# Aggregation loops by pairs of chunks in place of quads, with one one-hot buffer of each kind

## The edit

The walk goes by pairs (2 chunks, 128 in all): the table and the release counts are kept by pairs, and each turn of the loop handles one pair. `row_oh` and `row_w` have one buffer each. `g_hi` and `g_lo` keep four. VectorE writes `g_lo` ahead of `row_oh`, and its waits on `split_used` and `plain_used` ask for the visit just before in place of the one before that. The rest of the diff is names.

```diff
@@ -115,11 +115,11 @@
         lanes = route_r[:, EC:EC + TOPK * P].rearrange("p (k n) -> p k n", k=TOPK)
         ends = sb("ends", [P, 2, TILES], fp32)
         ends_i = sb("ends_i", [P, TILES], i32)
-        quad_tab = sb("quad_tab", [P, TILES + 1], i32)
-        quad_free = sb("quad_free", [1, QUADS], i32)
+        pair_tab = sb("pair_tab", [P, TILES + 1], i32)
+        pair_free = sb("pair_free", [1, PAIRS], i32)
         free_f = sb("free_f", [P, 1], fp32)
-        row_oh = sb("row_oh", [P, 2, P], f32r)
-        row_w = sb("row_w", [P, 2, P], fp32)
+        row_oh = sb("row_oh", [P, P], f32r)
+        row_w = sb("row_w", [P, P], fp32)
 
         scratch = sb("scratch", [P, 8, EC], fp32)
         src_i, dst_i, block_i = (scratch[:, j].bitcast(i32) for j in range(3))
@@ -341,14 +341,14 @@
             sp.dma_start(scattered.rearrange("p h n f -> p h (n f)"),
                          sort_dram.rearrange("(h t n) f -> t h (n f)", h=2, t=P)).then_inc(table_in, 16)
 
-            sp.wait_ge(quads_known, 1)
+            sp.wait_ge(pairs_known, 1)
 
             def pair_landed(i, j):
                 sp.wait_ge(gathered[j], (16 * PAIR) * i + 16 * PAIR)
                 sp.sem_inc(landed, 1)
 
             def quad_released(q):
-                used = sp.value_load(quad_free[0:1, q:q + 1], min_val=4, max_val=2 * (QUADS + TILES + 1))
+                used = sp.value_load(pair_free[0:1, 2 * q + 1:2 * q + 2], min_val=4, max_val=PAIRS + TILES + 2)
                 sp.wait_ge(plain_used, used)
                 sp.sem_inc(freed, 1)
 
@@ -656,21 +656,20 @@
                         precede(b - 1)
 
             def aggregate(b):
-                first = pe.value_load(quad_tab[0:1, bass.ds(b, 1)], min_val=0, max_val=QUADS - 1)
-                last = pe.value_load(quad_tab[0:1, bass.ds(b + 1, 1)], min_val=0, max_val=QUADS - 1)
+                first = pe.value_load(pair_tab[0:1, bass.ds(b, 1)], min_val=0, max_val=PAIRS - 1)
+                last = pe.value_load(pair_tab[0:1, bass.ds(b + 1, 1)], min_val=0, max_val=PAIRS - 1)
                 if within(b, 1):
                     pe.wait_ge(x1_done, b)
                 pe.matmul(psum[:, 0], one_r[:], bias_hi[:], start=True, stop=True)
-                with pe.Fori(first, last + 1) as q:
-                    for s in range(2):
-                        slot = bass.ds(((q + b) % 2) * 2 + s, 1)
-                        pe.wait_ge(split_ready, 4 * q + 4 * b + (2 * s + 1))
-                        pe.matmul(psum[:, 0], row_oh[:, s], g_hi[:, slot, :], start=False, stop=True, skip_group_check=True)
-                        pe.matmul(psum[:, 0], row_oh[:, s], g_lo[:, slot, :], start=False, stop=True, skip_group_check=True
-                                  ).then_inc(split_used, 1)
-                        pe.wait_ge(split_ready, 4 * q + 4 * b + (2 * s + 2))
-                        pe.matmul(psum[:, 0], row_w[:, s], ring[:, bass.ds((q % QUADS_RING) * QUAD + (2 * s + 1), 1), :],
-                                  start=False, stop=True, skip_group_check=True).then_inc(plain_used, 1)
+                with pe.Fori(first, last + 1) as p:
+                    slot = bass.ds((p + b) % 4, 1)
+                    pe.wait_ge(split_ready, 2 * p + 2 * b + 1)
+                    pe.matmul(psum[:, 0], row_oh[:], g_hi[:, slot, :], start=False, stop=True, skip_group_check=True)
+                    pe.matmul(psum[:, 0], row_oh[:], g_lo[:, slot, :], start=False, stop=True, skip_group_check=True
+                              ).then_inc(split_used, 1)
+                    pe.wait_ge(split_ready, 2 * p + 2 * b + 2)
+                    pe.matmul(psum[:, 0], row_w[:], ring[:, bass.ds((p % PAIRS_RING) * PAIR + 1, 1), :],
+                              start=False, stop=True, skip_group_check=True).then_inc(plain_used, 1)
                 pe.matmul(psum[:, 0], one_r[:], bias_lo[:], start=False, stop=True, skip_group_check=True
                           ).then_inc(agg_ready, 1)
 
@@ -811,15 +810,13 @@
             act.wait_ge(sorted_ready, 2)
 
             def aggregate(b):
-                first = act.value_load(quad_tab[0:1, bass.ds(b, 1)], min_val=0, max_val=QUADS - 1)
-                last = act.value_load(quad_tab[0:1, bass.ds(b + 1, 1)], min_val=0, max_val=QUADS - 1)
-                with act.Fori(first, last + 1) as q:
-                    for s in range(2):
-                        act.wait_ge(landed, 2 * q + (s + 1))
-                        act.wait_ge(split_used, 2 * q + 2 * b + (s + 1))
-                        nc.scalar.activation(g_hi[:, bass.ds(((q + b) % 2) * 2 + s, 1), :],
-                                             ring[:, bass.ds((q % QUADS_RING) * QUAD + 2 * s, 1), :], ACT.Copy,
-                                             scale=sew[:, bass.ds(QUAD * q + 2 * s, 1)]).then_inc(ghi_ready, 1)
+                first = act.value_load(pair_tab[0:1, bass.ds(b, 1)], min_val=0, max_val=PAIRS - 1)
+                last = act.value_load(pair_tab[0:1, bass.ds(b + 1, 1)], min_val=0, max_val=PAIRS - 1)
+                with act.Fori(first, last + 1) as p:
+                    act.wait_ge(landed, p + 1)
+                    act.wait_ge(split_used, p + b + 1)
+                    nc.scalar.activation(g_hi[:, bass.ds((p + b) % 4, 1), :], ring[:, bass.ds((p % PAIRS_RING) * PAIR, 1), :],
+                                         ACT.Copy, scale=sew[:, bass.ds(PAIR * p, 1)]).then_inc(ghi_ready, 1)
 
             def boundary(b):
                 if within(b, 1):
@@ -973,17 +970,16 @@
             scan3 = scan[:].rearrange("p (b k) -> p b k", b=TILES)
             last_count = scan3[:, :, EC - 1]
             st.add(v.tensor_copy(ends_i[:], last_count))
-            st.add(v.memset(quad_tab[:, 0:1], 0.0))
-            st.add(v.memset(quad_tab[:, TILES:], float(QUADS - 1)))
+            st.add(v.memset(pair_tab[:, 0:1], 0.0))
+            st.add(v.memset(pair_tab[:, TILES:], float(PAIRS - 1)))
             st.wait()
-            st(v.tensor_scalar(ends_i[:], ends_i[:], QUAD_SHIFT, None, ALU.logical_shift_right))
-            st(v.tensor_scalar(quad_tab[:, 1:TILES], ends_i[:, 0:TILES - 1], float(QUADS - 1), None, ALU.min))
-            st(v.tensor_copy(ends[:, 0, 1:], quad_tab[:, 1:TILES]))
+            st(v.tensor_scalar(ends_i[:], ends_i[:], PAIR_SHIFT, None, ALU.logical_shift_right))
+            st(v.tensor_scalar(pair_tab[:, 1:TILES], ends_i[:, 0:TILES - 1], float(PAIRS - 1), None, ALU.min))
+            st(v.tensor_copy(ends[:, 0, 1:], pair_tab[:, 1:TILES]))
 
             st(v.tensor_scalar(ends[:, 1, 1:], ends[:, 0, 1:], tok_f[:, 0:1], None, ALU.is_le))
             st(v.tensor_reduce(ends[:, 1, 0:1], ends[:, 1, 1:], AX.X, ALU.add))
-            st(v.tensor_scalar(free_f[:], ends[:, 1, 0:1], tok_f[:, 0:1], 2.0, ALU.add, ALU.add))
-            v.tensor_scalar(free_f[:], free_f[:], 2.0, None, ALU.mult).then_inc(free_c, 1)
+            v.tensor_scalar(free_f[:], ends[:, 1, 0:1], tok_f[:, 0:1], 3.0, ALU.add, ALU.add).then_inc(free_c, 1)
             work3 = work[:].rearrange("p (b k) -> p b k", b=TILES)
             for b in range(8):
                 v.wait_ge(prefix_ready, b + 1)
@@ -1225,22 +1221,21 @@
                 return acc[:, bass.ds(b, 1), :].rearrange("p a n -> p (a n)")
 
             def aggregate(b):
-                first = v.value_load(quad_tab[0:1, bass.ds(b, 1)], min_val=0, max_val=QUADS - 1)
-                last = v.value_load(quad_tab[0:1, bass.ds(b + 1, 1)], min_val=0, max_val=QUADS - 1)
+                first = v.value_load(pair_tab[0:1, bass.ds(b, 1)], min_val=0, max_val=PAIRS - 1)
+                last = v.value_load(pair_tab[0:1, bass.ds(b + 1, 1)], min_val=0, max_val=PAIRS - 1)
                 nodes = node_iota[:, bass.ds(b * P, P)]
-                with v.Fori(first, last + 1) as q:
-                    for s in range(2):
-                        slot = bass.ds(((q + b) % 2) * 2 + s, 1)
-                        split, plain = bass.ds(QUAD * q + 2 * s, 1), bass.ds(QUAD * q + (2 * s + 1), 1)
-                        v.wait_ge(split_used, 2 * q + 2 * b + (s + 3))
-                        v.tensor_scalar(row_oh[:, s], nodes, ssrc[:, split], None, ALU.is_equal)
-                        v.wait_ge(ghi_ready, 2 * q + 2 * b + (s + 1))
-                        v.scalar_tensor_tensor(g_lo[:, slot, :], ring[:, bass.ds((q % QUADS_RING) * QUAD + 2 * s, 1), :],
-                                               sew[:, split], g_hi[:, slot, :].bitcast(fp32),
-                                               ALU.mult, ALU.subtract).then_inc(split_ready, 1)
-                        v.wait_ge(plain_used, 2 * q + 2 * b + (s + 1))
-                        v.tensor_scalar(row_w[:, s], nodes, ssrc[:, plain], sew[:, plain],
-                                        ALU.is_equal, ALU.mult).then_inc(split_ready, 1)
+                with v.Fori(first, last + 1) as p:
+                    slot = bass.ds((p + b) % 4, 1)
+                    split, plain = bass.ds(PAIR * p, 1), bass.ds(PAIR * p + 1, 1)
```

(15 more changed lines are left out.)

## What the kernel has to compute

```python
def _L0_gnn_ref(H, W, bias, edge_row, edge_col, edge_val):
    HW = H @ W
    msgs = edge_val[:, None] * HW[edge_col]
    out = jax.ops.segment_sum(msgs, edge_row, num_segments=N_NODES)
    out = out + bias
    return jax.nn.relu(out)

def _L0_ffn_ref(x, gate_w, w1, w3, w2, sw1, sw3, sw2):
    ...
    top_scores, top_idx = jax.lax.top_k(scores, K)
    ...
    h = jax.nn.silu(jnp.einsum('ecd,edh->ech', buf, w1)) * jnp.einsum('ecd,edh->ech', buf, w3)
    y = jnp.einsum('ech,ehd->ecd', h, w2)
    ...
    shared = jax.nn.silu(xf @ sw1) * (xf @ sw3) @ sw2
    return (shared + routed).reshape(bs, slen, d)

x = x + _L0_gnn_ref(_layernorm(x, axis=-1), L0_gnn_W, L0_gnn_bias, src, dst, edge_weight)
x = x + _L0_ffn_ref(_layernorm(x, axis=-1)[None], ...)[0]
```

## The kernel as it stood

| | |
|---|---|
| median of 3 runs | 1062.07 us (1061.32 to 1062.2) |
| profiled execution's own time | 1061.64 us |
| its span in the trace | 1059.8 us |
| mean granted TensorE clock | 0.939 |
| busy shares | PE 86%, DVE 78%, POOL 60%, PE weight load 59%, ACT 51% |

### Its profile

The page is one execution under the profiler, slowest core; times in us unless marked ns, Lnnn a source line. Parts: engine busy times, 40 slices in busy tenths (PEclk is TensorE's granted clock), DMA queues, the critical chain, the costliest instruction groups (busy, mean ns, idle before and its releaser), DMA issues.

```text
span 1059.8 us, 17986 instructions
## 1 busy us (share of the span) xinstructions
PE 907.1 (86%) x3675; PEld 630.3 (59%) x3676; DVE 826.8 (78%) x1813; ACT 538.7 (51%) x936; POOL 639.6 (60%) x566
## 2 busy tenths in 40 slices
PE   2089999457999999999999996999999999999740
PEld 0056665224676666666666675777777777777530
DVE  7988888537877877777777766888888888888637
ACT  0068788323423333333333304778877787878620
POOL 1377777677777656666666772456565555556630
PEclk8589999778999999999999998999999999999975
DMA  9254211077777655555555362899989899996639
GB/s 350 86 101 138 94 31 37 26 213 212 214 208 207 175 164 169 168 171 175 171 176 176 112 248 92 293 332 326 331 331 336 326 333 328 333 334 232 245 114 390
DMA packets 86173, 225.09 MB, mean 212 GB/s; under 512 B 19743, under 2 KB 29983, under 8 KB 85634
## 3 DMA queue, kind: packets, MB, share of 16 engines
q1 hardware_dynamic: 45042, 131.62, 34.7%
q0 software_dynamic: 35328, 84.21, 27.0%
q10 hardware_dynamic: 5776, 8.98, 2.6%
HBM read 202.38 MB, written 39.12 MB: 228 GB/s over the span
## 4 chain that ended last, share of the span: by engine, by line
PE 48%; POOL 15%; DMA 11%; DVE 11%; issue 9%; ACT 5%; POOLq 0%; DVEq 0%; ACTq 0%; SPq 0%
PE psum L672 12%; POOL sort_dram L438 11%; PE psum L285 8%; DMA rows<-xn_dram,rec 8%; PE psum L287 7%; PE psum L286 7%; ACT sw_hi L853 4%; PE psum L668 4%; PE psum L669 3%; DVE sw_lo L1342 2%; POOL ys_dram L483 2%; PE psum L684 2%; POOL rows L459 1%; DMA rows<-xn_dram,stage 1%; DVE scan L969 1%
## 5 line engine op out<-in xcount | busy, mean ns | idle before, releaser
L459 POOL DMA_INDIRECT rows<-hw_dram,scan x256 | 259.2, 1012 | 128.6 <-issue 76.4
L820 ACT ACTIVATE gw_hi<-rows,scan x158 | 110.9, 720 | 263.7 <-PE psum L669 228.7
L285 PE MATMUL psum<-sw_hi,xt_hi 128*128 128x512 f32 x448 | 187.2, 418 | 4.2 <-DVE acc L1263 3.8
L286 PE MATMUL psum<-sw_hi,xt_lo 128*128 128x512 f32 x448 | 179.6, 401 | 0.0
L287 PE MATMUL psum<-sw_lo,xt_hi 128*128 128x512 f32 x448 | 179.5, 401 | 0.0
L438 POOL DMA_INDIRECT sort_dram<-rec,rows x112 | 126.1, 1126 | 69.2 <-DVEq L997 35.3
L672 PE MATMUL psum<-rows,row_w 128*128 x316 | 164.0, 601 | 0.0
L483 POOL DMA_INDIRECT ys_dram<-scratch,rec x56 | 83.0, 1482 | 131.3 <-ACT scratch L883 106.8
L1238 DVE SCALAR_TENSOR_TENSOR gw_lo<-rows,scan,gw_hi x158 | 118.4, 750 | 33.1 <-issue 17.9
L1342 DVE TENSOR_TENSOR sw_lo<-rows,sw_hi 128x2048 fp32r<-128x2048 f32 x48 | 110.1, 2293 | 36.8 <-ACT sw_hi L853 36.8
L479 POOL DMA_INDIRECT rows<-xn_dram,rec x60 | 103.0, 1717 | 23.1 <-issue 18.1
(11 more groups left out here) (247 smaller groups left out, 1829.1 us busy)
## 6 DMA issues: line engine op xcount, KB each, us to landing
rows<-in_L_ffn_w_dram SPq DMA_DIRECT2D x144, 512.0 KB, 6.2
scan<-in_L_ffn_w_dram SPq DMA_DIRECT2D x48, 512.0 KB, 6.1
ys_dram<-zeros SPq DMA_DIRECT2D x4, 2048.0 KB, 9.2
rows<-ys_dram SPq DMA_DIRECT2D x12, 512.0 KB, 8.1
acc<-in_x_dram SPq DMA_DIRECT2D x1, 4096.0 KB, 13.7
hw_dram<-scratch ACTq DMA_DIRECT2D x16, 256.0 KB
rows<-hw_dram,scan POOLq DMA_INDIRECT x256, 3.7
xn_dram<-scratch ACTq DMA_DIRECT2D x16, 256.0 KB, 3.9
```

The lines of the kernel that those rows point to most:

```text
L285: pe.matmul(o, a_hi, b_hi, start=first, stop=False)
L286: pe.matmul(o, a_lo, b_hi, start=False, stop=False)
L459: pool.indirect_dma_start(ring[:, PAIR * j + r], None, hw_dram, bass.IndirectOffsetOnAxis(sdst[:, t:t + 1], 0)).then_inc(gathered[j], 16)
L820: nc.scalar.activation(g_hi[:, bass.ds(((q + b) % 2) * 2 + s, 1), :], ring[:, bass.ds((q % QUADS_RING) * QUAD + 2 * s, 1), :], ACT.Copy, s ...
```

## Forecast, written ahead of the run

TensorE was taken as the bound at 1.32 us a visit; 58 us for 127 longer intervals, less 20 us for saved visits, made some 38 us more, so 1100 us, range 1080 to 1120.

## On the chip

Slower: a run takes 4.9% more time than it did.

| | before | after |
|---|---|---|
| median | 1062.13 us (1061.32 to 1062.31) | 1113.67 us (1113.62 to 1116.04) |
| ratio | | 1.0492, 95% interval 1.0474 to 1.051 |
| span of the profiled execution | 1059.8 us | 1111.9 us |

The change makes the kernel 51.5 us slower. The first extract is from the page of the changed kernel: the costliest groups, with count, busy us, mean ns and idle time before. It answers to the earlier trace rows.

What follows compares the result with a forecast made beforehand.

Steps and rivals of the forecast that it cites:

- TensorE's stream bounds the loops: Where the change acts, TensorE is busy without a gap from 260 to 580 us, one pair every 1.32 us.
- 15 visits fewer: In the loop, pairs make 143 visits in place of 158; at 1.32 us each the 15 are worth 20 us.
- a ring of plain matmul, notice, write and use: Through one `row_w`: 0.86, 0.43, 0.34 and 0.15 us, 1.78 a visit against 1.32; 127 intervals lengthen by 0.46, 58 us more.
- the notice: From a matmul's end on TensorE to the start of VectorE, which waited for it: 0.43 us.
- VectorE's own work fits below the ring: VectorE's work per visit, some 1.5 us with a turn of the loop at each pair, fits below 1.78 us.
- The sum: Over the whole kernel, 58 us more less the 20 us of visits saved: some 38 us slower.
- the gathers at the start hide a little: At the start of the kernel the gathers set the pace, hiding a little of the loss; no size given.
- The way to the other side: If the ring closes within 1.32 us, TensorE stays full and only saved visits show, 1042 us; chance of faster 0.08.

## Review

### Why the prediction was right, and where its size was off

The forecast was 1100 us, slower, and 1113.67 was measured. What sets the measured outcome is the single `row_w`: the quad kernel with that buffer alone made single took 1145.6 us against 1061.0, and with `row_oh` single as well 1142.4 against 1060.3, so one buffer costs 82 to 85 us. The walk by pairs gives some 29 us of it back: the changed kernel takes 28.7 us less than the quad kernel with single buffers, and its 16 loops 27.6 us less in the traces (319.1 and 291.5).

- **That TensorE's stream bounds the loops, at 1.32 us a visit.** Right for the kernel before.
- **15 visits fewer, worth 20 us.** The count was right, 143 against 158. Their worth is 20 us at the old pace, and 29 us at the pace that single buffers leave (28.7 us over 15 visits is 1.91 each). This is booking alone: the forecast charged its longer intervals to 143 visits and so had the same thing.
- **That the one `row_w` closes a ring of plain matmul, notice, write and use, 1.78 us.** The mechanism was right. Where nothing else stands in the way the interval was 1.71 us: in the quad kernel with single buffers, from a plain matmul at 462.83 to the next at 464.54. From a plain matmul's start to the next `row_w` it took 1.22 us there, forecast 1.29, because the notice of a matmul's end is some 0.36 us there and not 0.43. In the changed kernel it takes 1.32, since a plain matmul whose weights have to be loaded late lasts 1.12 us in its record against 1.02; with the 0.54 us up to the weight load that ring is 1.86. With `g_lo` written for half of the columns, so that this ring ends last in most visits, the pace was 1.89 us. So the ring was sized 0.11 us too short, some 14 us over 127 intervals: the forecast had no term for the late weight load, and from the write of `row_w` to TensorE's weight load 0.54 to 0.60 us passed in place of 0.49; the notice, 0.07 us shorter, made up for a part.
- **That VectorE's own work fits below the ring.** This is the step that failed. The size was near: where nothing holds it VectorE takes 1.39 us with a turn, forecast 1.5. But with one `row_w` it is held at the wait for the plain matmul's end, and the turn, the next `g_lo` and the next `row_oh` come only after that, so they are on the path and not below it. From one plain matmul's start over the held `row_w` (1.32 us), the turn (0.84 from there), `g_lo` (0.67), `row_oh` (0.46 to the weight load) and the split matmuls (0.57) to the plain matmul after the next it is 3.86 us for two visits, 1.93 each. The pace that was measured is 1.94. Halving the plain matmul's columns, 0.43 us less, brought the pace down by 0.25 and not by 0.43, as a ring through two visits asks. Halving `g_lo` brought it only from 1.94 to 1.89 and saved about 6 us, because the ring through one visit lies right below. So this step is worth some 6 us of the miss.
- **The sum.** 127 intervals of 1.94 in place of 1.78 make 20 us more than the forecast's 38, so 58 by its way of counting, and 51.5 was measured. The loops grew by 54.2 us, 237.3 to 291.5 over the 16 blocks. As forecast, the gathers at the start hide a little: the first block's loop grew by 1.1 us (25.4 to 26.5), a later one by 3.5 (13.98 to 17.47). The boundaries grew by 0.7 and what lies behind the last loop shrank by 2.4, which was not looked into. That the range held is in part these small terms, which ran against the two that were too low.
- **The way to the other side,** that TensorE stays full and only the saved visits show, at 1042 us, fell with the interval of 1.71 us even where no turn stands.

On the ring's notice the Trainium skill, page "Perfetto Trace Analysis", section "Tensor Engine Instruction (MATMUL, LD_WEIGHTS)", says that the end which the profiler gives for a matmul is computed, and that the semaphore is pushed only after PSUM has acknowledged all bytes. The traces agree in that VectorE was let go some time after the split matmul's stream had ended (by the start of the next matmul): 0.43 us in the trace before (421.10 to 421.53), and 0.32 in the quad kernel with a single `row_oh` (464.87 to 465.19).

What stays open: loops by pairs with two buffers of each kind, which would show the saved visits alone, were not run. By the rows it would have 143 visits, each with a turn. VectorE took 1.39 us for one that nothing held (444.69 to 446.08 in the changed kernel) and 1.47 from `g_lo` at 431.44 to `g_lo` at 432.91 in the run with half of the plain matmul; 143 of these are 199 to 210 us, against 1.32 x 158 = 209 for TensorE before. As an estimate from these rows, that kernel would have gained between nothing and 10 us, and not the full 20. Single buffers with VectorE's old order were not run either, so that the order costs nothing is shown for two buffers only.

### What to carry to other kernels

Where one engine writes a buffer and another reads it for most of the period, a single copy makes the period the sum of reading, notice, writing and loading; here 0.86 us of reading, 0.36 of notice and 0.49 of writing and loading turned 1.32 us a visit into 1.71 at least. Then follow the held engine's in-order stream past the wait: what it does for the next visit but one (here the loop's turn and two writes) is held too, and can close a longer ring. Fewer visits are paid at the pace of the new loop, so work out the new pace before counting them.

### What the runs showed of the hardware that was not expected

- What a turn of VectorE's loop, with the register work for the next buffers, adds depends on whether a wait stood ahead of it. In the loop by quads, `g_lo` followed `row_w` by 0.25 us without a turn, by 0.27 across a turn where nothing had held VectorE, and by 0.98 where `row_w` had just been held. By pairs it was 0.84 after a held `row_w`. The Trainium skill, page "Advanced Engine Details and Errata", section "Control Flow Timing", gives about 108 ns for a compare-and-branch; by that most of the 0.84 us is not the branch. No run here parts the two.
- A plain matmul (two records) that waits for its weights lasts 1.12 us in the records against 1.02 where they were loaded ahead, 0.10 us more, and the next `row_w` after it came 1.32 us from its start and not 1.22.
- TensorE's visits came 1.94 us apart and not 1.32, it was busy 37.57 of 40 us by the records, and its granted clock stayed at 1.00, the 2.4 GHz level. The row is of the changed kernel's table by windows (us, busy us and instructions of PE, PEld, DVE, ACT, POOL, then the clock, DMA share, GB/s):

```profile
460.00:500.00 40.00, 37.57 (x143) 22.20 (x142) 29.68 (x96) 10.88 (x16) 23.04 (x24) 1.00 0.60 172
```
